# First attention's inputs in three pieces, the last one issued behind the first scores, and a register load put ahead of two waits

### What is the reference?

```python
# layer 0, first stage: one key and value input for each of the 16 batches
q  = x + braak_embed[stage]          # stage = itok_B_0_5[b], one of 6 rows
s  = q @ key.T                       # key = value = fside_BxSxS_0
y  = softmax(s) @ value
# then, still in layer 0: attention with 16 heads of 8, rotary, causal, on y
x  = x + attention(y; Wq, Wk, Wv, Wo)
x  = x + mixture(gated_ffn(x))       # 5 experts by type and a shared one; top 2 of 8
# layer 1
x  = x + retention(pooling(x))
x  = x + quantized_ffn(subject_linear(x))
```

### Which lines change?

The inputs `xt` and `kt` come in three pieces of batches: 0 and 1, 2 and 3, 4 to 15. The first goes out right behind `idx`, the second behind the values of batch 0, the third behind the values of batch 1 and after SyncE has waited for the first scores (`a_s`). GpSimd loads the stage of batch 0 into its register before it waits for the embeddings and the inputs, where it stood behind both waits. GpSimd and TensorE wait for a piece at the first batch of it.

```diff
-    s_in = [sem("s_in_first"), sem("s_in_rest")]
+    s_in = [sem("s_in_first"), sem("s_in_next"), sem("s_in_rest")]
...
-    FIRST = 4
+    INPUTS = (0, 2, 4, B)
...
         sp.dma_start(idx[:, :, :], D["idx"]).then_inc(s_idx, 16)
-        sp.dma_start(xx[:, 1, 0:FIRST], D["xt"][:, 0:FIRST]).then_inc(s_in[0], 16)
-        sp.dma_start(kt[:, 0:FIRST], D["kt"][:, 0:FIRST]).then_inc(s_in[0], 16)
+
+        def inputs(i):
+            lo, hi = INPUTS[i], INPUTS[i + 1]
+            sp.dma_start(xx[:, 1, lo:hi], D["xt"][:, lo:hi]).then_inc(s_in[i], 16)
+            sp.dma_start(kt[:, lo:hi], D["kt"][:, lo:hi]).then_inc(s_in[i], 16)
+
+        inputs(0)
+
...
         for t in range(B):
             ge(sp, a_ytp, t - 1)
             sp.dma_start(vs[:, t % 2, :], ...).then_inc(s_vs[t % 2], 16)
+            if t == 0:
+                inputs(1)
             if t == 1:
-                sp.dma_start(xx[:, 1, FIRST:B], D["xt"][:, FIRST:B]).then_inc(s_in[1], 16)
-                sp.dma_start(kt[:, FIRST:B], D["kt"][:, FIRST:B]).then_inc(s_in[1], 16)
+
+                sp.wait_ge(a_s, 1)
+                inputs(2)
...
         pool.wait_ge(s_idx, 16)
-        pool.wait_ge(s_emb, 16)
-        pool.wait_ge(s_in[0], 32)
 
         def query(c):
 
-            if c == FIRST:
-                pool.wait_ge(s_in[1], 32)
             stage = pool.value_load(idx[0:1, 0, c:c + 1], min_val=0, max_val=5)
+            if c == 0:
+                pool.wait_ge(s_emb, 16)
+            if c in INPUTS:
+                pool.wait_ge(s_in[INPUTS.index(c)], 32)
             ge(pool, a_s, c - 1)
             pool.tensor_tensor(qts[:, c % 2, :], xx[:, 1, c, :], emb[...], ALU.add).then_inc(a_qt, 1)
...
             if is_in(c + 2):
-                if c + 2 == FIRST:
-                    pe.wait_ge(s_in[1], 32)
+                if c + 2 in INPUTS[1:]:
+                    pe.wait_ge(s_in[INPUTS.index(c + 2)], 32)
```

### What did one profiled run look like?

How to read it: one execution, slowest core, us unless ns; L and a number is a source line. 1 busy time by engine, 2 the same in 40 slices (tenths; PEclk the granted TensorE clock), 3 DMA queues, 4 the chain that set the end, 5 groups by cost and what they waited for, 6 DMA issues and landing times.

```text
span 418.3 us, 10881 instructions
## 1 busy us (share of the span) xinstructions
PE 387.4 (93%) x3697; PEld 301.3 (72%) x3699; DVE 241.6 (58%) x1045; ACT 180.0 (43%) x565; POOL 146.3 (35%) x347
## 2 busy tenths in 40 slices
PE   6989999999998998999998999899799999999796
PEld 2544565565564798999998978777577777777685
DVE  3185887887888542122244447875246777776445
ACT  1326665665664632223252532101245555554354
POOL 1347787787778420000020131030023333333310
PEclk9699999999999899999999999999889999999999
DMA  8220000000284122344443400000000000000002
GB/s 271 79 98 13 9 8 16 8 10 14 61 272 146 41 60 95 113 145 152 150 126 105 151 1 2 2 1 2 0 0 2 3 2 1 3 2 0 2 25 78
DMA packets 18743, 23.69 MB, mean 57 GB/s; under 512 B 3042, under 2 KB 10370, under 8 KB 18690
## 3 DMA queue, kind: packets, MB, share of 16 engines
q1 hardware_dynamic: 17538, 21.83, 16.5%
q10 hardware_dynamic: 1152, 1.18, 0.9%
HBM read 21.96 MB, written 1.05 MB: 55 GB/s over the span
## 4 chain that ended last, share of the span: by engine, by line
PE 63%; issue 15%; DVE 9%; POOL 7%; ACT 3%; DMA 1%; POOLq 1%; SPq 0%; DVEq 0%; ACTq 0%
PE ps L457 14%; PE ps L354 8%; PE ps L337 7%; PE ps L464 7%; PE ps L526 6%; DVE nsh L780 4%; POOL rs L1110 3%; PE ps L1170 3%; POOL qk L1103 2%; PE ps L511 2%; PE ps L444 2%; PE ps L436 2%; DMA kt<-in_kt 1%; PE ps L330 1%; DVE nmh L780 1%
## 5 line engine op out<-in xcount | busy, mean ns | idle before, releaser
L780 DVE CUSTOM_DVE_ANT_0 nsh<-causal,ps 128x128 f32<-128x128 f32 x256 | 55.9, 283 | 13.6 <-PE ps L337 12.2
L833 DVE TENSOR_TENSOR hid<-gel,ps 128x512 f32<-128x512 f32 x32 | 22.0, 688 | 60.6 <-ACT gel L695 60.6
L695 ACT ACTIVATE gel<-ps 128x512 f32<-128x512 f32 x32 | 19.1, 597 | 64.0 <-PE ps L457 63.9
L637 ACT ACTIVATE pth<-ps 128x512 f32<-128x512 f32 x64 | 34.6, 596 | 20.5 <-PE ps L342 20.5
L272 POOL TENSOR_SCALAR_AFFINE_SELECT pth<-pth 128x512 f32<-128x512 f32 x64 | 39.3, 639 | 10.8 <-ACT pth L637 10.7
L337 PE MATMUL ps<-kbd,qkr 32*128 32x512 f32 x128 | 36.1, 639 | 2.6 <-DVE nmh L780 1.4
L1103 POOL TENSOR_TENSOR qk<-rtm 128x256 f32<-128x256 f32 x16 | 11.6, 728 | 73.3 <-DVE rtm L1409 73.3
L457 PE MATMUL ps<-xx,ewi 128*128 128x128 f32 x256 | 31.9, 278 | 3.0 <-issue 2.9
L457 PEld LDWEIGHTS ps<-xx,ewi 128*128 128x128 f32 x256 | 29.8, 192 | 4.9 <-issue 4.8
L457 PE MATMUL ps<-xx,swi 128*128 128x128 f32 x256 | 31.7, 277 | 1.5 <-DVE hid L833 1.5
L526 PE MATMUL ps<-we,sc 128*128 128x128 f32 x256 | 32.8, 281 | 0.0
(11 more groups left out here) (187 smaller groups left out, 876.8 us busy)
## 6 DMA issues: line engine op xcount, KB each, us to landing
ewi<-in_ewi SPq DMA_DIRECT2D x32, 256.0 KB, 2.9
ewo<-in_ewo SPq DMA_DIRECT2D x16, 256.0 KB, 3.6
mk<-in_masks SPq DMA_DIRECT2D x16, 64.5 KB, 1.8
vs<-in_v SPq DMA_DIRECT2D x16, 64.0 KB, 1.8
out_dram<-fin SPq DMA_DIRECT2D x8, 128.0 KB, 1.8
xx<-in_xt SPq DMA_DIRECT2D x1, 768.0 KB, 7.9
kt<-in_kt SPq DMA_DIRECT2D x1, 768.0 KB, 9.4
wsub<-in_wsub SPq DMA_DIRECT2D x1, 516.0 KB, 4.8
```

The lines of the kernel that those rows point to most:

```text
L637: act.activation(pth[:, m % 2, HQ * g:HQ * (g + 1), :], turned_bank(m, g).rearrange("p (j q) -> p j q", j=HQ), ACT.Exp, scale=-1.0).then_i ...
L780: ins = dve.tensor_tensor_reduce(nsh[:, g % 2, j, :], causal[:, :], bank[3 + g % 2][:, j * P:(j + 1) * P], 1.0, -3 * NEG, ALU.add, ALU.min ...
L833: dve.tensor_tensor(hid[:, t % 2, w, :], gel[:, w, :], room[2 * w + 1], ALU.mult).then_inc(b_hid[w], 1)
```

### How long did it take before?

| | |
|---|---|
| time, median of 3 runs | 415.18 us (415.07 to 417.08) |
| profiled execution | 420.09 us, span 418.3 us |
| mean granted TensorE clock | 0.978 |
| PE busy | 387.4 us, 93% of the span |
| DVE busy | 241.6 us, 58% |
| ACT busy | 180.0 us, 43% |
| POOL busy | 146.3 us, 35% |
| DMA | 23.69 MB, of it 4.68 MB in the first 30 us |

### Faster or slower?

Run time went down by 0.79%.

The changed kernel took 413.0 us (median of 20 runs, 410.52 to 416.6). The kernel before took 417.13 us over 20 runs (414.12 to 421.47), of which its first three runs (415.18) were on the low side. The ratio is 0.9921, with a 95% interval of 0.9891 to 0.995: faster by 0.8%, about 3.3 us (2.1 to 4.5). The two medians lie 4.1 us apart.

What follows compares the result with a forecast made beforehand. The prediction took the first kt transfer to bound the opening. An earlier start of the scores (2.2 us) plus a held clock (2.3 us) made 4.5 us, giving 410.8 us, range 409.4 to 413.3.

Steps and rivals of the forecast that it cites:

- the two terms: In the opening: 2.2 us from an earlier start of the scores and 2.3 us from a held clock, 4.5 us together.
- The opening is bound by the first kt transfer: At the start: halved first pieces land kt near 5.4 us, not 7.17, and scores begin about 6.7, winning 2.2 us.
- The register load: GpSimd's load, most of the 1.14 us between landing and addition, is done by the landing; qts follows about 0.9 us behind.
- That 1.5 MB less competition helps the landing: At the start: taking 1.5 MB of later inputs out of competition helps the first pieces land near 5.4 us.
- The clock as the second term: From 11 to near 17 us: with the idle gap gone, the clock holds more often than not, worth 2.3 us.
- The rival: In the opening: earlier inputs alone make the gain and the clock is worth nothing; no chance was given.
- The size of the clock term for a full fall: First attention after the idle stretch: 39% of some 6 us at half clock, 2.3 us.
- The clock term taken whole: In the opening: the full 2.3 us counted in the likeliest time, 410.8 us if the clock holds.
- The level: Whole kernel: predicted time 410.8 us, range 409.4 to 413.3.
- the case that the clock falls all the same: In the opening: the clock drops despite the earlier scores, leaving 413.0 us.
- The way to a slower kernel, a fall put off onto denser work: After the first softmax wait: half clock covers two batches, some 3 us more against 2.2 won, 416.0 us; slower 0.04.

### Why the direction and the two terms were right, and the level, the whole clock term and one reason were not

The main cause of the measured gain of 0.8% (ratio 0.9921, 0.9891 to 0.995) is that the first scores start 2.1 us earlier and that TensorE, which sits idle for 0.4 us ahead of them in place of 2.4, can keep its full clock through the opening, which is worth up to 2.25 us more. In the two profiles the first product of the attention with heads starts at 15.11 us in place of 19.47, 4.36 us ahead. Each part was also had without the other. With five more warm-up products in the kernel before, the clock held without earlier inputs and the kernel was 0.5% faster (0.9953, 0.9926 to 0.9981). With five fewer in the changed kernel, the inputs were early, the clock fell in the profile and the kernel was 0.6% faster than before (0.994, 0.9912 to 0.9968). The two add up to more than the 0.8% measured; their intervals are wide enough for that.

**The opening is bound by the first kt transfer: right.** The prediction expected it to land near 5.4 us and the scores to begin at 6.7, 2.2 us ahead. They came at 5.89 and 6.80, 2.11 ahead. The landing was 1.28 us earlier and not 1.8; this cost the forecast of the scores only 0.1 us, because it had them wait for the end of the warm-ups (6.4 to 6.5 us) in any case. Four profiles with two batches in the first piece had the landing at 5.89 to 6.70 us, four with four batches at 7.17 to 8.41, medians of 6.1 and 7.4: the smaller piece is worth about 1.3 us. The smaller pieces were not tried without the other two edits.

**The register load: right.** From the landing to the addition it took 1.14 or 1.15 us in every kernel that loads the register behind the waits and 0.31 or 0.32 in every one that loads it ahead, 0.82 us won. The kernel before with nothing but this edit had a ratio of 0.9963 (0.9944 to 0.9982).

**That 1.5 MB less competition helps the landing: wrong.** The prediction held the later inputs back until the first scores and counted this as a reason for the early landing. With that wait taken out of the changed kernel kt landed at 6.15 us, within the 5.89 to 6.70 of the kernels that have it, and the time was 413.47 us, ratio 0.9922. With the wait alone put into the kernel before kt landed at 7.19 against 7.17, ratio 0.9979 (0.9953 to 1.0004). The 1.5 MB stand behind the first piece in the same queue, and no delay by them shows. The Trainium skill ("DMA: Bandwidth & Descriptors", section "Queues, rings and completion order") says that each DMA engine consumes the descriptors of a ring in order. These two runs agree with it. The wait costs nothing that can be measured either, as forecast: batch 4 needs its inputs after 20 us.

**The clock as the second term: right as a mechanism.** The forecast was 2.3 us. With five more warm-up products in the kernel before, and nothing else changed, the granted clock stayed at 1.00 where it had been 0.50 from 11 to 17 us, and the stretch from the scores to the first product of the attention with heads shrank from 10.56 to 8.31 us, 2.25 us. The other way round, with seven warm-ups in place of twelve in the changed kernel and an idle stretch of 2.59 us, the clock was at 0.50 again, the stretch 10.57 us and the time 414.77 us. The rival, that earlier inputs alone make the gain and the clock is worth nothing, falls with the first of these runs, in time and trace; the second speaks against it in the trace.

**The size of the clock term for a full fall: right, with luck.** The forecast took 39% of some 6 us. The fall lasted 6.8 us and the eight projection products took 1.06 us in place of 1.91, 45% less; by these figures it would have been 3.0 us. Measured are 2.25, a third of 6.8. At full clock TensorE again waits for the softmax, 0.25 us at 13.01 us where the kernel before had no wait, so not all of what the products win is kept. The two errors nearly cancel.

**The clock term taken whole: the step that failed.** The forecast put the full 2.3 us into its likeliest time, as if the clock either held or fell. It does not go by yes or no, and not the same way in each execution. In a profile of the changed kernel without the hold, with 0.57 us of idle time ahead of the scores, the clock was at half for 3.4 us and 1.54 of the 2.25 us were lost. The forecast was 4.4 us less in all; by the ratio it was 3.3 us (2.1 to 4.5), by the medians 4.1. That a clock term kept in part accounts for the difference fits this but is not measured in the time. How often the opening of the changed kernel keeps its clock is open, for only one execution of it was profiled. The mean clock of the runs is no direct answer. A fall of 6.8 us to half lowers the mean of 418 us by 6.8 x 0.5 / 418 = 0.008, and the means differ by 0.0073 (0.9888 in 20 runs of the changed kernel, 0.9815 in 58 of the kernel before), as if most of the fall were avoided. But the mean also holds the falls of later stages: the profiled execution of the changed kernel kept the clock in its opening and has a mean of 0.981, for it lost some 10 us to half clock in layer 1. Such falls also go with the spread of the kernel's times: its runs at 0.989 and more have a median of 411.7 us, those at 0.987 and less 415.3.

**The level: 2 us too low.** The forecast was 410.8 us and the median is 413.0. Most of these 2.2 us were in the starting point: three runs of the kernel before had a median of 415.18 us, twenty had 417.13, 1.95 us more. The remaining 0.25 us is 4.4 forecast less 4.1 between the medians. The prediction had also named 413.0 us, for the case that the clock falls all the same. That the median is just this number is chance: it comes from the higher start, not from a gain of 2.2 us alone.

**The way to a slower kernel, a fall put off onto denser work: did not come.** Where the clock fell late (the kernel without the hold) it was back at 13 us and the kernel was as fast as the changed one, as far as the intervals tell.

### What carries over to other kernels?

Idle time of TensorE ahead of the first real product can be paid twice: once as the wait and once as half clock over what follows, here 2.1 and up to 2.25 us. Read the landing of the first inputs, what stands between it and the first product, and the granted clock of the next ten microseconds together; make the first piece as small as the first steps need, and do register loads ahead of the waits. Pieces of one queue that are issued behind it need not be held back: look at whether they delay it before adding a wait. Take the level of a forecast from many runs, for three can lie 2 us off. Price a change of the opening at a mark close behind it, since falls of the clock elsewhere move the end of one execution by as much as the change.

### What did the runs show of the hardware?

- The granted clock of the windows is 1.00 from the start, yet twelve warm-up products took 5.14 us here, 0.43 apart, the pace that the same products have where the clock reads 0.50. In the kernel before, three of them took 1.49 us at 0.50 and 0.81 us at 1.00:

```profile
12.43 1.49 PE L330 MATMUL ps<-still 128*128 128x512 bf16 x3
...
18.40 0.81 PE L330 MATMUL ps<-still 128*128 128x512 bf16 x3
```

  The five more in the kernel with seventeen added only 1.1 to 1.5 us (6.39 in all), 0.2 to 0.3 each. So the clock in effect rises late in the warm-ups or behind them, which the column does not show, and not always at the same moment: the same twelve took 4.87, 4.97, 5.11, 5.14, 5.26 and 5.30 us in six executions.
- An idle stretch does not decide the clock by its length alone: it held after 1.72 us (seventeen warm-ups) and fell after 0.57 (no hold). The Trainium skill ("TensorE: Matmul & The Clock Gate", section "What's actually happening") calls the window in which the chip looks at the activity free-running, and the number of slow products at the start different from run to run. The warm-ups above agree with the second; that the phase of this window explains the 0.57 and the 1.72 is argued, not shown.
- In each of the eight profiled executions the clock also fell in layer 1, between 290 and 310 us, for 3 to 10 us, whatever happened in the opening.
- The landing of the same first piece differs between executions by over 1 us: 7.17, 7.19, 7.60 and 8.41 us with four batches. One profile is not enough to price a transfer at the start to better than that.
